# Output phase of a gated-attention kernel: 64-row matmuls with two accumulators, row sums on VectorE

### Which function is being tuned?

```python
q = _rope(jnp.einsum('bsd,hdp->bhsp', x, Wq))
k = _rope(jnp.einsum('bsd,hdp->bhsp', x, Wk))
gv = _gate(x, Wsel_v)
v = jnp.einsum('bsd,bhse,hedp->bhsp', x, gv, Wv)
att = jax.nn.softmax(jnp.einsum('bhsp,bhtp->bhst', q, k) / np.sqrt(P), axis=-1)
o = jnp.einsum('bhst,bhtp->bhsp', att, v)
go = _gate(x, Wsel_o)
src2 = jnp.einsum('bhsp,bhse,hepd->bsd', o, go, Wo)
src = _ln(src + src2, ln1_g, ln1_b)
src = _ln(src + jax.nn.relu(src @ W1 + b1) @ W2 + b2, ln2_g, ln2_b)
```

### What was edited?

- In the output phase each matmul over 128 rows becomes two over 64 rows, one for each head of the pair, into two accumulators in different banks of PSUM. Steps of two head pairs alternate, and the gates for both pairs are spread by two 64-row matmuls, one behind the other.
- The two accumulators are added on DVE (`tail_take`); before, ACT copied the one.
- The row sums of the softmax, which ACT's exponential accumulated, become a reduction on DVE (`d_sum`).
- The last tile's sums and their reciprocals come before the output phase, no longer inside its first steps; banks of PSUM are dealt out anew, with one bank for the hidden rows of the early tails.

```diff
+        def oT_banks(i):
+            return ps[:, 3:5, :] if i == TILES - 1 else ps[:, 4:6, :]
+
         def gt_bank(i):
-            return ps[:, 2 if i == TILES - 1 else 4, 0:2 * P].bitcast(BF16)
+            return ps[:, 3 if i == TILES - 1 else 4, 0:2 * P].bitcast(BF16)
...
-        ORDER = (0, 3, 4, 1, 5, 6, 2, 7)
+        ORDER = ((0, 3, 4, 1, 5, 6, 2, 7), (3, 0, 4, 5, 1, 6, 7, 2))
...
+        def step(s):
+
+            quad, j = s // (2 * E), s % (2 * E)
+            return quad, j % 2, ORDER[j % 2][j // 2]
+
         def direct(s):
 
-            return ORDER[s % E] < DIRECT
+            return step(s)[2] < DIRECT
...
+        acc = [(ps[:, 0, :], ps[:, 5, :]), (ps[:, 3, :], ps[:, 4, :])]
+        BC = [ps[:, 1, :], ps[:, 6, :], ps[:, 7, :], ps[:, 2, :]]
...
-            a, h0, h1 = (1, 6, 7) if n == QUARTERS - 1 else (4, 2, 3)
+            a, h0, h1 = (1, 6, 7) if n == QUARTERS - 1 else (0, 5, 2) if n == QUARTERS - 2 else (0, 5, 5)
...
-                            mm = pe.matmul(T[HD * a:HD * a + HD, P * k + SEQ * b:P * k + SEQ * b + SEQ],
+                            at = P * (k % 4) + SEQ * b
+                            mm = pe.matmul(oT_banks(i)[HD * a:HD * a + HD, bank, at:at + SEQ],
...
-                pe.wait_ge(f_e.sem, f_e.at(i))
+                pe.wait_ge(f_add.sem, f_add.at(i))
...
-            def spread(hf, s):
-                if s >= 3:
+            def spread_two(hf, s):
+                if s >= 4:
                     pe.wait_ge(p_gm.sem, p_gm.at(hf, s - 2))
-                pe.matmul(BC[s % 3], sel[:, s // E % 2 * E + ORDER[s % E], :],
-                          goT_all[:, s // 16, hf * HTOK:(hf + 1) * HTOK],
-                          start=True, stop=True).then_inc(p_bc.sem, 1)
+                for k in (s, s + 1):
+                    quad, pair, e = step(k)
+                    rows = slice(HD * pair, HD * pair + HD)
+                    pe.matmul(BC[k % 4], sel[rows, pair * E + e, :],
+                              goT_all[rows, quad, hf * HTOK:(hf + 1) * HTOK], start=True,
+                              stop=True).then_inc(p_bc.sem, 1)
+
+            def by_head(hf, w, moving, first_pass=False, last_pass=False):
+
+                for a in range(2):
+                    rows = slice(HD * a, HD * a + HD)
+                    mm = pe.matmul(acc[hf][a], w[rows], moving[rows], start=first_pass and a == 1, stop=last_pass,
+                                   skip_group_check=True)
+                return mm
 
             def main(hf, s):
 
-                hp, e = s // E, ORDER[s % E]
+                quad, pair, e = step(s)
+                hp = 2 * quad + pair
                 if direct(s):
                     pe.wait_ge(p_gm.sem, p_gm.at(hf, s + 1))
-                    pe.matmul(acc[hf], wo_now[:, hp, e, :], g_ring[s % RING], start=False, stop=False,
-                              skip_group_check=True).then_inc(p_main.sem, 1)
+                    by_head(hf, wo_now[:, hp, e, :], g_ring[s % RING], s == 0).then_inc(p_main.sem, 1)
                 else:
                     q = splits(s) - 1
                     hi, lo = [w[:, hp, e, :] for w in wo_part]
                     pe.wait_ge(p_hi.sem, p_hi.at(hf, q + 1))
-                    pe.matmul(acc[hf], lo, g_hi[:, q % 4, :], start=False, stop=False, skip_group_check=True)
-                    pe.matmul(acc[hf], hi, g_hi[:, q % 4, :], start=False, stop=False,
-                              skip_group_check=True).then_inc(p_main.sem, 1)
+                    by_head(hf, lo, g_hi[:, q % 4, :])
+                    by_head(hf, hi, g_hi[:, q % 4, :]).then_inc(p_main.sem, 1)
 
             def low(hf, s):
 
                 q = splits(s) - 1
+                quad, pair, e = step(s)
                 pe.wait_ge(p_lo.sem, p_lo.at(hf, q + 1))
-                pe.matmul(acc[hf], wo_part[0][:, s // E, ORDER[s % E], :], g_lo[:, q % 4, :], start=False,
-                          stop=(s == STEPS - 1), skip_group_check=True).then_inc(p_low.sem, 1)
+                by_head(hf, wo_part[0][:, 2 * quad + pair, e, :], g_lo[:, q % 4, :],
+                        last_pass=(s == LAST_SPLIT)).then_inc(p_low.sem, 1)
...
-                for s in range(AHEAD):
-                    spread(hf, s)
+                for s in range(0, AHEAD, 2):
+                    spread_two(hf, s)
                 for s in range(STEPS + LATE):
-                    if s + AHEAD < STEPS:
-                        spread(hf, s + AHEAD)
+                    if s % 2 == 0 and s + AHEAD < STEPS:
+                        spread_two(hf, s + AHEAD)
                     if s < STEPS:
-                        if hf == 0 and s % E == 0:
-                            pe.wait_ge(wo_split.sem, s // E + 1)
+                        if hf == 0 and s % (2 * E) == 0:
+                            pe.wait_ge(wo_split.sem, 2 * (s // (2 * E)) + 2)
...
+                if n < QUARTERS - 2 and k >= 1:
+                    pe.wait_ge(*t_relu.at(n, k))
+                if n >= QUARTERS - 2 and k >= 2:
...
-                    d_sums(last)
...
+            d_sums(last)
+            pe.wait_ge(f_att.sem, f_att.at(last))
+            pe.wait_ge(f_rcs.sem, f_rcs.at(last))
             experts(0, first_half)
...
-                    e = act.activation(p_f[:, h, :], A[:, SEQ * h:SEQ * h + SEQ], ACT.Exp, bias=f_mx[:, h:h + 1],
-                                       accum_out=f_sum[:, h:h + 1])
+                    e = act.activation(p_f[:, h, :], A[:, SEQ * h:SEQ * h + SEQ], ACT.Exp, bias=f_mx[:, h:h + 1])
...
-            def tail_take(n):
-                act.wait_ge(p_low.sem, p_low.at(n // 2))
-                act.activation(r1T[:, columns(n)], acc[n // 2][:, columns(n)], ACT.Copy).then_inc(t_acc.of(n), 1)
...
-            tail_take(0)
-            tail_take(1)
-            experts(1, lambda s: early_tails(s, (13, 16, 17, 18, 19), tail))
-            tail_take(2)
-            tail_take(3)
+            experts(1, lambda s: early_tails(s, ((0, 13), (1, 16), (2, 18), (3, 20), (4, 22)), tail))
...
+            def d_sum(i):
+                dve.wait_ge(f_e.sem, f_e.at(i))
+                dve.tensor_reduce(f_sum[:], p_f[:], AX_X, ALU.add).then_inc(f_add.sem, 1)
...
+                if d is not None:
+                    d_sum(d)
...
+            def tail_take(n):
+                dve.wait_ge(p_low.sem, p_low.at(n // 2))
+                dve.tensor_copy(r1T[:, columns(n)], acc[n // 2][0][:, columns(n)]).then_inc(t_half.of(n), 1)
+                dve.wait_ge(*t_half.at(n))
+                dve.tensor_tensor(r1T[:, columns(n)], acc[n // 2][1][:, columns(n)], r1T[:, columns(n)],
+                                  ALU.add).then_inc(t_acc.of(n), 1)
...
-                    dve.tensor_tensor(g_ring[s % RING], BC[s % 3],
-                                      oT_all[:, s // E, hf * HTOK:(hf + 1) * HTOK], ALU.mult).then_inc(p_gm.sem, 1)
+                    quad, pair, e = step(s)
+                    dve.tensor_tensor(g_ring[s % RING], BC[s % 4],
+                                      oT_all[:, 2 * quad + pair, hf * HTOK:(hf + 1) * HTOK],
+                                      ALU.mult).then_inc(p_gm.sem, 1)
...
+            d_sum(TILES - 1)
             for k in range(2):
                 wo_low(k)
             dve.wait_ge(fs_src.sem, fs_src.at(TILES - 1))
             dve.wait_ge(xs_keep.sem, xs_keep.at(TILES - 1))
             dve.tensor_copy(z2_t, src_all[:, 0:HT, :]).then_inc(p_res.sem, 1)
+            d_divide(TILES - 1)
             dve.wait_ge(f_es.sem, f_es.at(TILES - 1))
             experts(0, first_half)
             dve.tensor_copy(z2_t, src_all[:, HT:2 * HT, :]).then_inc(p_res.sem, 1)
+            tail_take(0)
+            tail_take(1)
             tail_bias()
-            experts(1, lambda s: early_tails(s, (5, 9, 25, 29, 30, 31), tail))
+            experts(1, lambda s: early_tails(s, ((0, 5), (1, 9), (2, 25), (3, 29), (4, 30), (5, 31)), tail))
+            tail_take(2)
+            tail_take(3)
```

More of the change, by code:

```diff
@@ L337, in build @@
         f_pt, f_att, f_pv, f_rcs = sem("f_pt"), sem("f_att"), sem("f_pv"), sem("f_rcs")
-        f_sm, f_otev, f_pvh = sem("f_sm"), sem("f_otev"), sem("f_pvh", 2)
+        f_add, f_sm, f_otev, f_pvh = sem("f_add"), sem("f_sm"), sem("f_otev"), sem("f_pvh", 2)
         f_y, f_vg, f_es = sem("f_y", H), sem("f_vg", H), sem("f_es", 3 * H // 2)
@@ L357, in early_tails @@
             for n in range(2):
-                if s - TAIL_SHIFT * n in at:
-                    tail(n, at.index(s - TAIL_SHIFT * n))
+                for k, t in at:
+                    if s - TAIL_SHIFT * n == t:
+                        tail(n, k)
         def late_tails(steps, tail):
@@ L375, in build @@
         t_acc, t_rt, t_bn, t_mv = [quarter_sem(*a) for a in (("t_acc",), ("t_rt",), ("t_bn", QT), ("t_mv", QT))]
+        t_half = quarter_sem("t_half")
         t_r, t_z, t_zt, t_y1 = [quarter_sem(*a) for a in (("t_r", 2), ("t_z", QT), ("t_zt",), ("t_y1",))]
@@ L392, in build @@
```

(40 more changed lines are left out.)

### Where does the old version spend its time?

One profiled execution on the slowest core, in us unless ns is written; L12 is line 12 of the kernel. 1 busy time (PEld: TensorE's weight loads), 2 busy tenths in 40 slices (PEclk: granted clock), 3 DMA queues, 4 the chain that ended last, 5 costly groups with the idle time before them and its releaser, 6 DMA issues.

```text
span 460.8 us, 8845 instructions
## 1 busy us (share of the span) xinstructions
PE 405.2 (88%) x3288; PEld 281.5 (61%) x3288; DVE 334.7 (73%) x638; ACT 228.8 (50%) x682; POOL 324.0 (70%) x383
## 2 busy tenths in 40 slices
PE   0864699999999999999999798589999999999965
PEld 0553378687787786877877566345555556556633
DVE  2535889788797897888978976568877685885723
ACT  1276336648467466484675444545443354244231
POOL 4124477868688788696888979758898696796721
PEclk9955779999999999999999999989999999999979
DMA  8900000000000000000020035300000000000000
GB/s 293 365 2 1 1 1 1 1 1 2 2 1 1 1 2 2 2 1 1 2 92 2 1 92 177 98 1 1 1 1 0 0 2 1 0 13 1 0 14 23
DMA packets 5307, 13.92 MB, mean 30 GB/s; under 512 B 784, under 2 KB 1936, under 8 KB 5264
## 3 DMA queue, kind: packets, MB, share of 16 engines
q1 hardware_dynamic: 5264, 13.35, 8.4%
HBM read 12.83 MB, written 0.52 MB: 29 GB/s over the span
## 4 chain that ended last, share of the span: by engine, by line
PE 68%; ACT 13%; DVE 9%; POOL 6%; issue 2%; DMA 1%; DVEq 0%; SPq 0%; POOLq 0%; ACTq 0%
PE ps L745 8%; ACT p_f L940 7%; PE ps L736 6%; PE ps L539 5%; PE ps L556 5%; PE ps L557 4%; PE ps L558 4%; PE ps L759 4%; PE ps L752 4%; PE ps L751 4%; PE ps L474 3%; PE ps L626 3%; PE ps L588 3%; PE ps L564 2%; PE ps L496 2%
## 5 line engine op out<-in xcount | busy, mean ns | idle before, releaser
L1239 DVE TENSOR_TENSOR gy<-ps,gate 128x512 f32<-128x512 f32 x128 | 84.6, 683 | 20.0 <-PE ps L558 8.0
L1523 POOL TENSOR_TENSOR gy<-gy 128x512 f32<-128x512 f32 x64 | 84.1, 1314 | 11.1 <-DVE gy L1239 10.9
L1589 POOL TENSOR_TENSOR g_lo<-gy,g_hi 128x512 fp32r<-128x512 f32 x54 | 71.2, 1333 | 23.2 <-ACT g_hi L1068 22.7
L1455 DVE TENSOR_TENSOR gy<-ps,oT_all 128x512 f32<-128x512 f32 x88 | 59.2, 685 | 25.7 <-PE ps L736 21.9
L556 PE MATMUL ps<-wv_hi,srcT_hi 128*128 128x512 f32 x128 | 59.4, 464 | 4.0 <-DVE gy L1239 3.2
L1068 ACT ACTIVATE g_hi<-gy 128x512 fp32r<-128x512 f32 x54 | 33.9, 631 | 55.3 <-DVE gy L1455 44.6
L736 PE MATMUL ps<-goT_all,late_w 128*128 128x512 bf16 x128 | 49.2, 390 | 4.4 <-DVE gy L1455 4.4
L1525 POOL TENSOR_TENSOR gy<-gy 128x256 f32<-128x256 f32 x64 | 49.4, 772 | 5.0
L557 PE MATMUL ps<-wv_lo,srcT_hi 128*128 128x512 f32 x128 | 51.5, 402 | 0.0
L558 PE MATMUL ps<-wv_hi,srcT_lo 128*128 128x512 f32 x128 | 51.3, 401 | 0.0
L1529 POOL TENSOR_TENSOR v<-gy 128x128 f32<-128x128 f32 x64 | 31.1, 485 | 22.5 <-PE ps L626 18.0
(11 more groups left out here) (204 smaller groups left out, 874.2 us busy)
## 6 DMA issues: line engine op xcount, KB each, us to landing
oT_all<-in_Wv SPq DMA_DIRECT2D x8, 512.0 KB, 11.1
big_w<-in_Wo SPq DMA_DIRECT2D x8, 512.0 KB, 3.5
x_all<-in_x SPq DMA_DIRECT2D x1, 512.0 KB, 3.6
c_all<-in_ctx SPq DMA_DIRECT2D x1, 512.0 KB, 4.4
gy<-in_mask SPq DMA_DIRECT2D x1, 512.0 KB, 5.8
Wq_sb<-in_Wq SPq DMA_DIRECT2D x1, 512.0 KB, 7.1
Wk_sb<-in_Wk SPq DMA_DIRECT2D x1, 512.0 KB, 7.8
late_w<-in_const_sel SPq DMA_DIRECT2D x1, 512.0 KB, 3.5
```

Of the source, the lines that this page charges most:

```text
L1239: dve.tensor_tensor(gy[:, h % 4], Y[h % 2].rearrange("p (e n) -> p e n", e=E), gate[:, i % 2, 0, h, :].unsqueeze(2).broadcast_to([P, E, HD ...
L1455: dve.tensor_tensor(g_ring[s % RING], BC[s % 3], oT_all[:, s // E, hf * HTOK:(hf + 1) * HTOK], ALU.mult).then_inc(p_gm.sem, 1)
L1523: pool.tensor_tensor(g[:, :, 0:4, :], g[:, :, 0:4, :], g[:, :, 4:8, :], ALU.add).then_inc(f_es.sem, 1)
L1589: pool.tensor_tensor(g_lo[:, q % 4, :], g_ring[s % RING], g_hi[:, q % 4, :].bitcast(F32), ALU.subtract).then_inc(p_lo.sem, 1)
```

### What were the times without the change?

| | before |
|---|---|
| median of 3 runs | 463.16 us (462.02 to 463.62) |
| the profiled execution | 462.57 us, span 460.8 us |
| busy over the span: PE, DVE, POOL, ACT | 88%, 73%, 70%, 50% |
| PE busy from 310 to 350 us | all of it, granted clock 1.00 |
| POOL, `g_lo` of the split steps (L1589) | 80 of 1.33 us: 71.2 + 34.5 us busy |
| DVE, products of the steps (L1455) | 128 of 0.685 us: 59.2 + 27.1 us busy |
| ACT, copy of the first accumulator (L1073) | 2 in 0.66 us |
| DVE, bias added between the halves (L1415) | 1.21 us |

### What was expected?

The prediction took PE to bound both touched stages. Its terms, -6 for the row sums, -8 for the 64-row pairs and +3.5 added, gave -10.5 us, about 453 us, range 444 to 465.

### Did it help?

New time over old: 0.9873, so faster.

The changed kernel takes 457.12 us (median of 4 runs, 456.89 to 457.31) against 463.13 us of the kernel before in the same job: ratio 0.9873, 95% interval 0.9855 to 0.9892. It is faster by 6.0 us, inside the range, and by a little over half of what was forecast. The spans of the two profiles, 460.8 and 455.2 us, differ by 5.6 us.

The account below looks back on a forecast made before the run.

Parts of the forecast that it names:

- Row sums: First part: exponentials without read-outs, row sum on DVE during PE's transposes, take back most of PE's 7.3 us wait: -6 us.
- That start: Ahead of the output phase: the sums moved there were to add +0.5 us.
- the added terms: Output phase costs: about +2 us between the halves, +1 at the end, +0.5 for sums ahead of it; +3.5 in all.
- Two 64-row matmuls side by side: Output phase: paired products cost what they did, 128 spreads cost half, about 15 us off; only half counted, -8 us.
- Between the halves and at the end: Output phase: DVE adds accumulators, then bias, before gating again, about +2 us; the same addition at the end, +1 us.
- The way to the other side: Output phase: pairs overlap like scores, 17% above ideal on 110 us, +18 us, near 464 us; slower had chance 0.22.
- The half that was held back from the spreads: Output phase: 7 us of the spreads' 15 us not counted, for imperfect overlap and POOL's 107 us of subtractions.

### Why was the prediction right, and where its sizes were off?

The kernel is faster by 6.0 us (463.13 to 457.12 us, ratio 0.9873, interval 0.9855 to 0.9892), where 10.5 us (453 us) had been forecast within 444 to 465 us. The main cause, by the medians, is the move of the row sums: with it alone the old kernel takes 458.7 us, 4.2 us less, and with it undone the new one takes 460.3 us. The 64-row output phase brings 2.6 us by itself, because the second half pays its gain back: 16 float32 matmuls of the feed-forward part over 128 rows, which stand among the 64-row steps, cost 13.4 us in the new kernel and 6.4 us in the old.

- *Row sums, forecast at -6 us.* The mechanism was right, the size too big. Without read-outs 16 exponentials take 3.37 us and not 4.73, and all of PE's 7.3 us of waits behind them are gone; the last tile's transposes start 7.2 us earlier. But this gain had to pass the start of the output phase, where 3.6 us of it were lost: DVE's list (row sum 1.21 us, low parts of the weights 2.62, residual 0.94, reciprocals) now ends last, as part of it no longer hides behind the exponentials. Alone the move is worth 4.2 us, on top of the 64-row phase 3.2 us. That start had been put at +0.5 us; it was the most mis-sized of the added terms. PE idled 3.2 us for the reciprocals, and the granted clock was 0.50 and 0.54 over the next 10 us. The wait was thus followed by a loss of its own, of varying size: in the new kernel without the 16 feed-forward matmuls of the second half, the same wait was followed by some 3 us at the lower clock, and the same first matmuls took 8.0 us and not 10.5.
- *Two 64-row matmuls side by side.* Right, and better than assumed: a pair takes 0.23 us, as one matmul over 128 rows does, two spreads take 0.23 us instead of 0.46, and direct products in float32 keep their 0.86 us. The forecast had held back half of the 15 us, for imperfect overlap and for GpSimd's 107 us of subtractions. Neither reason showed: pairs overlap fully, and without those 16 feed-forward matmuls the new kernel's second half and tail ran 3.1 us faster than the old one's, with the same subtractions. In the first half PE waited 3.2 us behind the residual's copies after the change and 3.6 us before it. That half became 4.8 us shorter with the long stretch at the lower clock, and 7.2 us shorter in that run with the short one, against the 7.4 us of 32 pairs.
- *The term that was missing.* What ate the gain is the change of rows. A feed-forward matmul over 128 rows among 64-row ones costs 0.3 us more in the starts, and a transpose of the tail 0.25 us. Taking the 16 feed-forward matmuls out saved 7.0 us more in the new kernel than in the old, so its lead grew from 6.0 to 12.7 us; and putting the spreads back on 128 rows, which adds up to 64 such changes, made it 23.5 us slower, with 0.28 us for the change in each pair. One bank for the hidden rows, tried in the old kernel, changed nothing (ratio 1.0011), so it isn't the bank. Of the 7.0 us, 16 x 0.3 = 4.8 us is seen in the starts. By the profiles, where the difference is 8.4 us, 5.9 us lie in the second half and the tail, and about 2 us in the first half, which holds none of these matmuls and where the clock differed; the 1.1 us between 4.8 and 5.9 are not assigned.
- *Between the halves and at the end, forecast at +2 and +1 us.* Right: the first gated step comes 4.3 us after the residual's copy instead of 2.1, and the end takes 0.7 us more.
- *The way to the other side.* Pairs that overlap only like the score matmuls, 17% above ideal, did not occur. The 31 ns of the 64-column scores and the 66 ns of the 32-row ones were no measure for matmuls of 512 columns, where 0.23 us was measured for the pair.

The half that was held back from the spreads thus stood, by luck, for a real loss with another cause.

### What carries over to other kernels?

When a stage goes over to another row tiling, count the matmuls of the old shape that are left inside it: here each visit to 128 rows and back cost 0.25 to 0.3 us, and 22 visits cost about 6 us (an estimate from the starts), most of the 7.4 us that the smaller tiles had saved in that half. A gain on one stage has to be followed through the next one's start: ask which engine's list ends last once the old wait is gone. Where a small reduction rides along on many short instructions, price its read-outs (here 1.36 us for 16) against one wide reduction (1.21 us) on an engine that is waiting anyway.

### What did the hardware show beyond that?

Two 64-row matmuls with 512 columns ran fully side by side in all three kinds of data used here: bf16 and rounded float32 0.23 us for a pair, float32 0.86 us, with nothing lost between the kinds. A wait of 3.2 us ahead of a stage was followed by nearly 10 us at half the clock in one execution and by about 3 us in another with the same matmuls; in both, the eight small matmuls at its start took 2.05 us, where the kernel before took 1.13 us for them at full clock.
